# A decoder block on one core: relative scores laid out by query in scratch, one load per batch, and two score buffers in the mixing stage

## The diff under test

The scratch tensor of the relative scores changes its order. It held, for each place n of a head in its group and each of the 128 rows, the values by query and key; now it holds for each row the values by query, then n, then key. So the 4 x 100 values that one query of one row has are contiguous (1,600 bytes, before 400), and a batch is loaded by one DMA where four did it. The copies out of PSUM write `rs` in the new order. The tile `rel` has the new order too, and the additions read it with a stride. In the mixing stage a second score buffer `sc1` is added, and batches take turns on the two, so an addition waits for the transposes of two batches ago, not of the last one.

```diff
-        rel_d = dram("rel_scratch", (HP, P, T * T))
+        rel_d = dram("rel_scratch", (P, T * HP * T))
...
-        self.rel, self.sc = (pair[0:T, n * NH * T:(n + 1) * NH * T].rearrange("q (h k) -> q h k", h=NH) for n in (0, 1))
+        self.rel = pair[0:T, 0:NH * T].rearrange("q (o h k) -> q o h k", o=HG, h=HP)
+        self.sc = pair[0:T, NH * T:2 * NH * T].rearrange("q (h k) -> q h k", h=NH)
...
-        rs = sb("rs", [P, NS, HP, QS * T])
+        rs = sb("rs", [P, NS, QS, HP, T])
...
-                    sp.dma_start(rel_d[:, :, n * QS * T:(n + 1) * QS * T].rearrange("h p f -> p h f"),
-                                 rs[:, n % NS, :, :]).then_inc(st[n % NS], DMA)
+                    sp.dma_start(rel_d[:, n * QS * HP * T:(n + 1) * QS * HP * T],
+                                 rs[:, n % NS].rearrange("p q h k -> p (q h k)")).then_inc(st[n % NS], DMA)
...
-                copy(rs[:, n % NS, hs, o:o + QB * T], pr[:, hs, 0:QB * T]).then_inc(ok, 1)
+                copy(rs[:, n % NS, o:o + QB, hs, :],
+                     pr[:, hs, 0:QB * T].rearrange("p h (q k) -> p q h k", q=QB)).then_inc(ok, 1)
...
+        sc = [lead.sc, sb("sc1", [T, NH, T])[:]]
...
                 def load_rel(b):
                     if after(b, 1):
                         sp.wait_ge(add_ok, HG * b)
-                    for n in range(HP):
-                        heads = row(rel_d[n].rearrange("(o b) f -> b o f", b=B), b)
-                        sp.dma_start(rel[:, n * HG:(n + 1) * HG, :],
-                                     heads.rearrange("o (q k) -> q o k", q=T)).then_inc(ld_rel, DMA)
+                    heads = row(rel_d.rearrange("(o b) f -> b o f", b=B), b)
+                    sp.dma_start(rel.rearrange("q o h k -> q o (h k)"),
+                                 heads.rearrange("o (q f) -> q o f", q=T)).then_inc(ld_rel, DMA)
...
-                            if after(b, 1):
-                                dve.wait_ge(pt_ok, HG * (b - 1) + n + 1)
-                            nc.vector.tensor_tensor(sc[:, h, :].rearrange("q h k -> q (h k)"), p_s[n][0:T, 0:HP * T],
-                                                    rel[:, h, :].rearrange("q h k -> q (h k)"), ALU.add).then_inc(add_ok, 1)
+                            if after(b, 2):
+                                dve.wait_ge(pt_ok, HG * (b - 2) + n + 1)
+                            nc.vector.tensor_tensor(sc[par][:, h, :], p_s[n][0:T, 0:HG * T].rearrange("q (o k) -> q o k", o=HG),
+                                                    rel[:, :, n, :], ALU.add).then_inc(add_ok, 1)
...
+                        dve.wait_ge(prob_ok, HG * b)
                         nc.vector.reciprocal(rsum[:], sums[:]).then_inc(rec_ok, 1)
```

More of the change, by code:

```diff
@@ L513, in load_rel @@
         sp.wait_ge(self.wolo_ok, 1)
-        for n in range(HP):
-            heads = rel_d[n].rearrange("(o b) f -> b o f", b=B)[0]
-            sp.dma_start(self.rel[:, n * HG:(n + 1) * HG, :],
-                         heads.rearrange("o (q k) -> q o k", q=T)).then_inc(self.ld_rel, DMA)
+        heads = rel_d.rearrange("(o b) f -> b o f", b=B)[0]
+        sp.dma_start(self.rel.rearrange("q o h k -> q o (h k)"),
+                     heads.rearrange("o (q f) -> q o f", q=T)).then_inc(self.ld_rel, DMA)
     def scores(self, pe, qt, kt, bank):
@@ L528, in add @@
     def add(self, dve, bank):
-        dve.wait_ge(self.ld_rel, HG * DMA)
+        dve.wait_ge(self.ld_rel, DMA)
         for n in range(HG):
@@ L532, in add @@
             dve.wait_ge(self.qk_ok, n + 1)
-            self.nc.vector.tensor_tensor(self.sc[:, h, :].rearrange("q h k -> q (h k)"), bank[0:T, n, 0:HP * T],
-                                         self.rel[:, h, :].rearrange("q h k -> q (h k)"), ALU.add).then_inc(self.add_ok, 1)
+            self.nc.vector.tensor_tensor(self.sc[:, h, :], bank[0:T, n, 0:HG * T].rearrange("q (o k) -> q o k", o=HG),
+                                         self.rel[:, :, n, :], ALU.add).then_inc(self.add_ok, 1)
     def peak(self, dve):
@@ L1109, in read_out @@
                 hs = slice(half * HALF, (half + 1) * HALF)
-                n, o = e // (QS // QB), e % (QS // QB) * QB * T
+                n, o = e // (QS // QB), e % (QS // QB) * QB
                 eng.wait_ge(r_ok, e + 1)
@@ L1246, in phase_mix @@
         qt, kt, vt, memt, xin = (first[n] for n in ("qt", "kt", "vt", "memt", "xin"))
-        rel, sc, nmax, sums, rsum = lead.rel, lead.sc, lead.nmax, lead.sums, lead.rsum
+        rel, nmax, sums, rsum = lead.rel, lead.nmax, lead.sums, lead.rsum
+        sc = [lead.sc, sb("sc1", [T, NH, T])[:]]
         pt = sb("pt", [T, NH, T])
@@ L1407, in step @@
                             h = slice(n * HP, (n + 1) * HP)
-                            nc.gpsimd.tensor_tensor(sc[:, h, :], sc[:, h, :],
+                            nc.gpsimd.tensor_tensor(sc[par][:, h, :], sc[par][:, h, :],
                                                     rsum[:, h].unsqueeze(2).to_broadcast([T, HP, T]),
@@ L1432, in _, with exp @@
             def _(act):
-                def exp(heads):
+                def exp(heads, par):
                     for h in heads:
-                        last = nc.scalar.activation(sc[:, h, :], sc[:, h, :], ACT.Exp, bias=nmax[:, h:h + 1],
+                        last = nc.scalar.activation(sc[par][:, h, :], sc[par][:, h, :], ACT.Exp, bias=nmax[:, h:h + 1],
                                                     scale=SCALE, accum_out=sums[:, h:h + 1])
@@ L1456, in step @@
                         act.wait_ge(nmax_ok, b + 1)
-                        exp(range(3))
+                        exp(range(3), par)
                     b = i
@@ L1466, in step @@
                     if there(b):
-                        exp(range(3, NH)).then_inc(exp_ok, 1)
+                        exp(range(3, NH), par).then_inc(exp_ok, 1)
                     b = i
@@ L1504, in step @@
                     if there(b):
-                        dve.wait_ge(ld_rel, HG * DMA * (b + 1))
+                        dve.wait_ge(ld_rel, DMA * (b + 1))
                         for n in range(HG):
@@ L1508, in step @@
                             dve.wait_ge(qk_ok, HG * b + n + 1)
-                            if after(b, 1):
-                                dve.wait_ge(pt_ok, HG * (b - 1) + n + 1)
-                            nc.vector.tensor_tensor(sc[:, h, :].rearrange("q h k -> q (h k)"), p_s[n][0:T, 0:HP * T],
-                                                    rel[:, h, :].rearrange("q h k -> q (h k)"), ALU.add).then_inc(add_ok, 1)
+                            if after(b, 2):
+                                dve.wait_ge(pt_ok, HG * (b - 2) + n + 1)
+                            nc.vector.tensor_tensor(sc[par][:, h, :], p_s[n][0:T, 0:HG * T].rearrange("q (o k) -> q o k", o=HG),
+                                                    rel[:, :, n, :], ALU.add).then_inc(add_ok, 1)
                         dve.wait_ge(add_ok, HG * (b + 1))
-                        nc.vector.tensor_reduce(nmax[:], sc, axis=AX_X, op=ALU.max).then_inc(max_ok, 1)
+                        nc.vector.tensor_reduce(nmax[:], sc[par], axis=AX_X, op=ALU.max).then_inc(max_ok, 1)
                         dve.wait_ge(max_ok, b + 1)
@@ L1607, in scores_out, with softmax_t @@
                         pe.wait_ge(add_ok, HG * b + n + 1)
-                def softmax_t(b, part):
+                def softmax_t(b, par, part):
                     for n in part:
@@ L1616, in softmax_t @@
                         for j in range(HP):
-                            last = nc.tensor.transpose(p_pt[n % 2][0:T, j * T:(j + 1) * T], sc[:, n * HP + j, :],
+                            last = nc.tensor.transpose(p_pt[n % 2][0:T, j * T:(j + 1) * T], sc[par][:, n * HP + j, :],
                                                        ident[0:T, 0:T])
@@ L1710, in step @@
                 def step(i, par):
-                    for stage, b in ((lambda b: softmax_t(b, range(2)), i + 1), (scores, i + 2), (before_down, None),
+                    for stage, b in ((lambda b: softmax_t(b, 1 - par, range(2)), i + 1), (scores, i + 2), (before_down, None),
                                      (lambda b: down(b, 1 - par, range(2)), i - 1),
-                                     (lambda b: softmax_t(b, range(2, HG)), i + 1),
+                                     (lambda b: softmax_t(b, 1 - par, range(2, HG)), i + 1),
                                      (lambda b: down(b, 1 - par, range(2, CC)), i - 1), (after_down, None),
```

## The computation

```python
q, k, v = proj(Wq, bq), proj(Wk, bk), proj(Wv, bv)            # (b, h, s, 32) of layernorm(x)
rel_pos = rel_emb[clip(q_index - k_index, -512, 512) + 512]    # (s, s, 32)
scores = einsum('bhqd,bhkd->bhqk', q, k)
scores = scores + einsum('bhqd,qkd->bhqk', q, rel_pos)         # relative scores: (32, 16, 100, 100)
attn = softmax(scores / sqrt(32))
local_ctx = einsum('bhqk,bhkd->bhqd', attn, v)
global_attn = (sigma_q @ M) / (sigma_q @ z + 1e-6)             # sigma_q = elu(q) + 1
x = x + (gate * local_ctx + (1 - gate) * global_attn) @ Wo.T + bo
x = x + gelu(layernorm(x) @ ctx.T) @ ctx                       # per batch, ctx is (722, 512)
x = x + experts(layernorm(x))
```

## Baseline

| what | value |
|---|---|
| median time of the kernel, 3 runs | 1604.32 us |
| the profiled execution: time | 1601.29 us |
| the profiled execution: span | 1599.5 us |
| TensorE matmuls (PE), busy | 1499.5 us, 94% |
| TensorE weight loads (PEld), busy | 1111.2 us, 69% |
| VectorE (DVE), busy | 811.1 us, 51% |
| ScalarE (ACT), busy | 766.9 us, 48% |
| GpSimd (POOL), busy | 224.4 us, 14% |
| DMA packets | 170328, of them 60482 under 512 B |
| DMA bytes | 254.79 MB |
| mean granted TensorE clock | 0.977 |

### Profiler output for the unedited kernel

The page is one execution under the profiler, slowest core; times in us unless marked ns, Lnnn a source line. Parts: engine busy times, 40 slices in busy tenths (PEclk is TensorE's granted clock), DMA queues, the critical chain, the costliest instruction groups (busy, mean ns, idle before and its releaser), DMA issues. The chain is left out here.

```text
span 1599.5 us, 27130 instructions
## 1 busy us (share of the span) xinstructions
PE 1499.5 (94%) x9291; PEld 1111.2 (69%) x9291; DVE 811.1 (51%) x1507; ACT 766.9 (48%) x2048; POOL 224.4 (14%) x306
## 2 busy tenths in 40 slices
PE   4999999995998999999999989899999999999998
PEld 4888887874555555555555545788888788888887
DVE  5767655554444444444444445565455454544444
ACT  3646563333776666666666663442322322223232
POOL 1000000002332222222223323310000000000000
PEclk9999998997999999999999999999999999999999
DMA  5444527986787888877777886412020100201010
GB/s 151 159 150 141 186 103 257 365 287 192 240 253 247 261 261 257 259 254 247 247 247 247 257 286 191 141 49 73 1 80 1 61 20 1 80 0 67 0 41 14
DMA packets 170328, 254.79 MB, mean 159 GB/s; under 512 B 60482, under 2 KB 89282, under 8 KB 170254
## 3 DMA queue, kind: packets, MB, share of 16 engines
q1 hardware_dynamic: 170254, 253.80, 49.1%
HBM read 187.41 MB, written 66.36 MB: 159 GB/s over the span
## 5 line engine op out<-in xcount | busy, mean ns | idle before, releaser
L1862 ACT ACTIVATE p_h_hi<-p_ph,p_b_col 128x512 fp32r<-128x512 f32 (+2 forms) x112 | 72.1, 643 | 295.7 <-PE p_ph L61 295.6
L1435 ACT ACTIVATE p_rel_sc<-p_rel_sc,p_nmax 100x100 f32<-100x100 f32 x496 | 179.9, 365 | 40.5 <-DVE p_nmax L1516 40.5
L1925 DVE SCALAR_TENSOR_TENSOR arena<-p_po,p_gts,arena 128x512 f32<-128x512 f32 x180 | 134.9, 750 | 112.9 <-PE p_po L61 112.3
L1684 PE MATMUL p_px<-p_cn,p_gt 128*100 128x512 f32 (+1 forms) x384 | 182.3, 612 | 0.1
L59 PE MATMUL p_ph<-p_xnt_hi,p_w_lo 128*128 128x512 f32 (+2 forms) x448 | 168.6, 376 | 7.2 <-PEq L1319 4.2
L1660 PE MATMUL p_pup<-p_ct,p_xnt 128*100 128x360 f32 (+1 forms) x512 | 164.3, 473 | 9.2 <-ACT p_xnt L1463 7.2
L60 PE MATMUL p_ph<-p_xnt_lo,p_w_hi 128*128 128x512 f32 (+2 forms) x448 | 165.8, 370 | 0.0
L61 PE MATMUL p_ph<-p_xnt_hi,p_w_hi 128*128 128x512 f32 (+2 forms) x448 | 165.7, 370 | 0.0
L59 PE MATMUL p_po<-p_w_hi,p_h_lo 128*128 128x512 f32 x400 | 156.8, 392 | 2.1 <-DVE p_h_lo L1899 2.1
L60 PE MATMUL p_po<-p_w_lo,p_h_hi 128*128 128x512 f32 x400 | 155.8, 390 | 0.0
L61 PE MATMUL p_po<-p_w_hi,p_h_hi 128*128 128x512 f32 x400 | 155.8, 390 | 0.0
(11 more groups left out here) (237 smaller groups left out, 2927.6 us busy)
## 6 DMA issues: line engine op xcount, KB each, us to landing
p_ct<-in_ctx_t SPq DMA_DIRECT2D x32, 1444.0 KB, 7.7
p_cn<-in_ctx_n SPq DMA_DIRECT2D x32, 1280.0 KB
rel_scratch<-p_rs SPq DMA_DIRECT2D x10, 2000.0 KB, 8.4
p_rel_sc<-rel_scratch SPq DMA_DIRECT2D x128, 156.2 KB
p_w_raw<-in_w SPq DMA_DIRECT2D x32, 256.0 KB, 2.9
p_xt<-in_x SPq DMA_DIRECT2D x8, 800.0 KB
xn_scratch<-p_xn SPq DMA_DIRECT2D x8, 800.0 KB
q_scratch<-p_q SPq DMA_DIRECT2D x8, 800.0 KB, 3.6
```

The source lines that it names most:

```text
L1435: last = nc.scalar.activation(sc[:, h, :], sc[:, h, :], ACT.Exp, bias=nmax[:, h:h + 1], scale=SCALE, accum_out=sums[:, h:h + 1])
L1684: last = nc.tensor.matmul(p_x2[0:T, :], gt[0:r, c, :], cn[par][0:r, c, :], start=c == 0, stop=c == CC - 1)
L1862: nc.scalar.activation(h_hi[:, slot(e, j), 0:n], p_h[j][:, 0:n], ACT.Gelu, bias=bias)
L1925: nc.vector.scalar_tensor_tensor(out=dst, in0=p_o[u % 3][:], scalar=gts[g.par][:, t, e:e + 1], in1=acc[:, t, :], op0=ALU.mult, op1=ALU.add ...
```

## A guess before measuring

The prediction took TensorE to bound the mixing stage. Some 33 us of its waits plus about 2 us at the stage's start gave 1604 - 35 = 1569 us, taken as 1570, with a range of 1558 to 1593 us.

## Measured

The kernel now needs 2.2% more time.

| what | before | after |
|---|---|---|
| median time | 1605.1 us (4 runs) | 1641.26 us (4 runs) |
| ratio to before, 95% interval | | 1.0222 [1.0188, 1.0255] |
| the profiled execution: span | 1599.5 us | 1640.3 us |
| first and last start of the matmuls of the mixing (`p_px`) | 410.0 and 999.5 us | 412.2 and 1040.4 us |
| DMA packets, of them under 512 B | 170328, 60482 | 127128, 8322 |

The kernel became slower by 36 us. The two profiled executions differ by 40.8 us, and 38.7 us of that lie between the first and the last mixing matmul (628.2 us after against 589.5 us before). So the loss is in the mixing stage, spread over its steps. A step is there the time from the end of one batch's transposed-context load to the end of the next; by the DMA packet records, over 24 steps, it grew from 19.09 to 20.30 us.

What follows compares the result with a forecast made beforehand.

Steps and rivals of the forecast that it cites:

- TensorE bounds the mixing stage: Mixing stage: TensorE was taken as the limit, busy 138 of 150 us at full clock, DMA engines busy 80%.
- One load with a quarter of the pieces should take a few microseconds of the queue.: Issuing queue, mixing stage: one relative load takes a few microseconds where four of 400-byte pieces hold it for 10.1 us.
- the context loads go out early, x meets an almost empty queue: Mixing stage: x, last load of its step, lands well before the exponentials are over, so GpSimd scales at once.
- The sum of 33 us from the waits for the probabilities and for v: Mixing stage: nearly all of TensorE's waits, 29.8 us for scaled probabilities and 5.7 us for v, would go, say 33 us.
- About 2 us at the start of the stage: Start of the mixing stage: about 2 us gained where VectorE waits 9.5 us for a relative load.
- The second score buffer keeps additions from waiting: Mixing stage: a second score buffer keeps the earlier additions from waiting for the transposes; no separate size given.
- The copies of the second stage cost the same: Second stage: the copies should cost the same, since the elements are as many.
- The way to the slower side, a denser TensorE at a lower clock, with 1628 us: Mixing stage: TensorE clock granted 0.90, 59 us lost over 590 us less 35 gained, about 1628 us; slower had chance 0.05.

## Review

### Why the prediction was wrong

The main cause of the measured outcome: the mixing stage was paced by the two DMA engines that carry a share of every load, not by TensorE, and the single relative load of 1,600-byte pieces lengthened the step of these two from 19.09 to 20.30 us. Over 31 steps that is 37.5 us; the kernel lost 36 us. With the context load of 82 rows split into 80 and 2, which moves 35 packets off each of the two, the same change ran its step in 18.03 us. With the new layout loaded by four DMAs of 400-byte pieces the loss was gone (1.000 [0.9975, 1.0026] of the time before).

How the load lengthened the step is shown in part. It let the other DMA engines run most of a step ahead of the two: the packets of one transposed-context load were spread over 12.8 us, before 5.9 us, and each took longer. With that lead bounded, by making the queue wait until x was used before it issued the transposed context, and with the single load kept, the spread was 5.0 us, the step 19.41 us, and the kernel took 1.0039 [1.0013, 1.0065] of the time before instead of 1.0222. But the lead can't be all of it: four loads of 1,600-byte pieces had a spread of 11.4 us and a step of only 19.56 us.

Point by point:

- **"TensorE bounds the mixing stage", as it is busy for 138 of 150 us while the DMA engines are busy for 80%.** This is the step that failed. The 80% is a mean over 16 engines with very unequal shares. Three things in the trace of before could have told it: the issuing queue had almost no wait for any engine (between 430 and 950 us: 3.9 us for a store that had to land, 1.9 us for VectorE), so the loads paced themselves; x was late by about 13 us in every one of 30 steps, as when the queue ahead of it is always full; and some loads have 82 or 100 rows. Moving 35 packets of 2,048 bytes per step off each of the two busiest engines, by issuing the 82 rows as 80 and 2 in the kernel before, gave 0.9696 [0.9664, 0.9727] and took TensorE to 507 busy us of 520. So TensorE would set the step at about 17.5 us, not at 19.1.
- **"One load with a quarter of the pieces should take a few microseconds of the queue."** True: 1.5 us. But **"the context loads go out early, x meets an almost empty queue"** did not follow. The 10.1 us were mostly not the cost of making the load: the same four loads took 2.2 us at the start of the stage, with an empty queue. The rest reads as the queue waiting for room. With longer pieces this wait moved to the loads behind (3.5, 2.3 and 5.0 us), and x still landed 14.8 us after its issue.
- **The sum of 33 us from the waits for the probabilities and for v.** The chain is real: GpSimd waits for x, TensorE waits for GpSimd. But an early x was not needed to end TensorE's wait, only a shorter step of the two busiest engines. With the 82 rows split and the change in place, GpSimd still stood idle 12.2 us a step for x, and TensorE waited 5.3 us in 520 for the probabilities. With the change alone that wait grew to 46 us over the stage.
- **About 2 us at the start of the stage.** VectorE waited there 9.8 us for the relative load, before 9.5 us. Nothing was gained: VectorE's first addition began 4.2 us after the four loads of 400-byte pieces were issued (377.4 less 373.2 us), and 6.4 us after the single load was (379.1 less 372.7 us). The line after:

```profile
379.06 0.57 DVE L1512 TENSOR_TENSOR p_sc<-p_pxt,p_rel_sc 100x400 f32<-100x400 f32 x1 [9.78 <-DMA p_rel_sc<-rel_scratch]
```

- **The second score buffer keeps additions from waiting.** It changed nothing: 1.000 [0.9976, 1.0024] alone. It was off the path.
- **The copies of the second stage cost the same.** Right: 1200 and 1007 ns for one, before and after.
- **The way to the slower side, a denser TensorE at a lower clock, with 1628 us.** The clock did fall, from 0.99 to 0.93 between 430 and 950 us, but with a TensorE that idled longer, not a denser one (43 of 520 us idle, before 36). In the two densest kernels (500 and 507 of 520 us busy) the clock was 1.00. The lower clock is where most of the loss shows on TensorE: per step it was busy 18.6 us, before 17.8, and idle 1.7 us, before 1.3. That is why its waits alone don't add up to the 36 us. But it is not what set the step: the loads waited for a compute engine for only 2.5 us in 520, so a slower TensorE could not have held them back, and with the 82-row load split the step was 18.03 us.

How much the packets were disturbed can be estimated. Where the records show the least traffic, the packets of one engine follow each other in 64, 80 and 114 ns (1,600, 2,048 and 2,888 bytes, two in flight), and in 20 ns for 400 bytes (the first relative loads, ten engines with 240 to 250 packets in half a microsecond). For one of the two engines that gives 160 x 20 + 24 x 64 + 111 x 80 + 32 x 114 ns = 17.3 us before, and with 40 x 64 ns for the relative load 16.6 us after. Undisturbed, the change would have been worth 0.6 us per step. In fact the step was 1.8 us longer than that before and 3.7 us longer after: the disturbance doubled, and grew by three times the gain.

Still open: by what path the packets disturb each other more when the DMA engines are at different loads, why four loads of 1,600-byte pieces lost so much less (0.5 us a step against 1.2) with nearly the same spread, and how much of that comes from the order of the pieces. No run here separates these. The bounded lead gave back 0.9 of the 1.2 us; 0.3 us are not accounted for.

### What to carry to other kernels

A mean DMA share of 80% can hide an engine that never rests. Where the issuing queue waits for nobody and issue times of several microseconds turn up, count on how many engines each load runs (here 128, 96 and 80 rows used 16, 100 rows used 10 and 82 rows used 2) and add up the busiest one before any other saving; splitting 82 rows into 80 and 2 was worth 3%. A long issue in a full queue can be waiting and not work (10.1 us here, 2.2 us in an empty queue): shortening that load's list of pieces then moves the wait behind it, and can let the other engines run ahead.

### What the runs showed of the hardware

- A load of 82 rows ran on two DMA engines and one of 100 rows on ten, as the number of 4-byte packets per step shows (152 to 122 when four 100-row loads became one, 122 to 138 when 82 rows became 80 and 2).
- The room of the queue seems to be counted in packets, not in bytes. This is an estimate. When the relative issue of before ended at 725.1 us, its last packet was 3.0 us away, at 29 ns each some 100 packets of 400 bytes for one engine. When x was issued after, it was 11.9 to 14.8 us from its use (end and start of the issue); at 98 ns each (20.30 us over 207 packets) that is some 120 to 150 packets of 1,600 to 2,888 bytes. This would let packets of 400 bytes keep the engines together (a transposed-context load was spread over 5.9 us) and packets of 1,600 bytes let them drift apart (12.8 us); no run varies the room.
- The same 2,888-byte packets of the same load took 135 ns on the average when its packets were spread over 5.9 us, 150 ns when over 12.8 us, and 138 ns when the lead was bounded and the spread 5.0 us.
